# Band matrices of the read columns only, built by a tree of additions; GpSimd's preparation reordered; two small products of layer 2 moved

**Trace summary.** The page is one execution under the profiler, slowest core; times in us unless marked ns, Lnnn a source line. Parts: engine busy times, 40 slices in busy tenths (PEclk is TensorE's granted clock), DMA queues, the critical chain, the costliest instruction groups (busy, mean ns, idle before and its releaser), DMA issues.

```text
span 4268.4 us, 129656 instructions
## 1 busy us (share of the span) xinstructions
PE 4089.7 (96%) x49344; PEld 3153.3 (74%) x49344; DVE 2998.0 (70%) x5336; ACT 2170.3 (51%) x3270; POOL 1407.0 (33%) x1125
## 2 busy tenths in 40 slices
PE   5999999999999997999999999999999999999995
PEld 4999999999999997766666666666666666666662
DVE  7778888888888887566666666666666666666666
ACT  2555555555555553344644644654654554564554
POOL 3111111111111111444443543444443443444441
PEclk7999999999999998999999999999999999999998
DMA  1344444444444443835435535534634534544632
GB/s 42 84 121 124 125 125 125 125 124 125 125 125 125 125 125 98 192 84 129 116 89 134 126 84 122 137 87 109 144 84 115 134 91 108 137 99 98 142 83 69
DMA packets 366300, 486.27 MB, mean 114 GB/s; under 512 B 30048, under 2 KB 292448, under 8 KB 341600
## 3 DMA queue, kind: packets, MB, share of 16 engines
q1 hardware_dynamic: 362928, 484.73, 45.9%
q10 hardware_dynamic: 3248, 0.24, 0.1%
HBM read 350.65 MB, written 134.22 MB: 114 GB/s over the span
## 4 chain that ended last, share of the span: by engine, by line
PE 87%; DVE 6%; ACT 3%; issue 3%; POOL 1%; ACTq 0%; DMA 0%; DVEq 0%; SPq 0%; POOLq 0%
PE bank L853 22%; PE bank L682 19%; PE bank L837 13%; PE bank L674 11%; PE bank L667 8%; PE bank L872 5%; PE bank L890 5%; PE bank L881 4%; DVE gate L1419 1%; PE bank L842 1%; ACT t_gate L1036 1%; DVE split L1379 1%; ACT t_out L1041 1%; DVE t_out L1131 1%; ACT t_gate L1013 1%
## 5 line engine op out<-in xcount | busy, mean ns | idle before, releaser
L853 PE MATMUL bank<-split,w_hi 128*128 128x512 f32 x4608 | 1209.1, 407 | 0.0
L628 POOL TENSOR_TENSOR split<-rawc,split 64x640 fp32r<-64x640 f32 (+1 forms) x512 | 785.4, 1534 | 819.6 <-DVE split L1379 781.1
L853 PEld LDWEIGHTS bank<-split,w_hi 128*128 128x128 f32 x4608 | 833.9, 190 | 189.5 <-issue 19.5
L968 ACT ACTIVATE res<-bank 128x512 f32<-128x512 f32 x1024 | 556.2, 595 | 802.5 <-PE bank L674 802.5
L1390 DVE SCALAR_TENSOR_TENSOR gate<-bank,col_o,t_gate 64x512 f32<-64x512 f32 x512 | 380.7, 744 | 823.7 <-ACT t_gate L1013 765.9
L682 PE MATMUL bank<-t_out,res 128*64 128x68 f32 x24576 | 844.1, 225 | 2.5 <-DVE res L1205 2.5
L674 PE MATMUL bank<-t_out,res 64*128 64x134 f32 x8192 | 835.4, 281 | 3.2 <-DVE res L1187 3.2
L1013 ACT ACTIVATE t_gate<-bank,col_o 64x512 f32<-64x512 f32 x512 | 350.2, 684 | 949.3 <-PE bank L853 944.6
L682 PEld LDWEIGHTS bank<-t_out,res 128*64 128x64 f32 x24576 | 771.3, 137 | 68.3 <-DVE res L1205 2.8
L1187 DVE TENSOR_TENSOR res<-res,bank 128x512 f32<-128x512 f32 x1024 | 658.2, 684 | 197.9 <-ACT res L968 184.1
L674 PEld LDWEIGHTS bank<-t_out,res 64*128 64x128 f32 x8192 | 734.0, 187 | 3.7 <-DVE res L1187 3.6
(11 more groups left out here) (140 smaller groups left out, 3233.9 us busy)
## 6 DMA issues: line engine op xcount, KB each, us to landing
rawc<-l_out SPq DMA_DIRECT2D x192, 576.0 KB, 7.5
res<-in_x SPq DMA_DIRECT2D x256, 256.0 KB, 3.0
l_out<-res SPq DMA_DIRECT2D x256, 256.0 KB, 2.3
stage<-l_out SPq DMA_DIRECT2D x512, 128.0 KB, 2.9
res<-l_out SPq DMA_DIRECT2D x128, 512.0 KB, 6.8
out_y<-t_out SPq DMA_DIRECT2D x256, 256.0 KB, 3.1
rawc<-l_out SPq DMA_DIRECT2D x64, 544.0 KB, 7.2
stage<-in_L_conv_pw_w ACTq DMA_DIRECT2D x4, 32.0 KB, 3.2
```

The costliest lines, as they stand in the source:

```text
L628: pool.tensor_tensor(low, rawc[lanes, slot, half * HALF_ROWS + lo:half * HALF_ROWS + hi, :], low, ALU.subtract).then_inc(split_done, 1)
L853: mm = nc.tensor.matmul(acc[:, :], w_hi[:, t, :], window(slice(0, P), i % 2, t), start=False, stop=(t == 8), skip_group_check=True)
L968: nc.scalar.activation(z[:, par, c, :, :].rearrange("p m u -> p (m u)"), bank[(1, 5)[par] + c][:, :], ACT.Copy, scale=SLOPE).then_inc(z_sc ...
```

**Starting point.**

| | before |
|---|---|
| median of 3 runs | 4269.52 us (4269.36 to 4279.39) |
| profiled execution: own time, span of the trace | 4270.2 us, 4268.4 us |
| mean granted TensorE clock | 0.988 of full speed |
| TensorE products (PE) | 4089.7 us busy, 96% of the span |
| VectorE (DVE) | 2998.0 us, 70% |
| ScalarE (ACT) | 2170.3 us, 51% |
| GpSimd (POOL) | 1407.0 us, 33% |
| chain that ended last | PE 87%, DVE 6%, ACT 3%, issue 3%, POOL 1% |

**Computes.**

```python
# layer 0: both filters are 12 x 12
y = (x + bias).reshape(b * c, 1, h, w)
y = repeat(repeat(y, 2, axis=2), 2, axis=3)
y = conv_same(y, up_filter)
y = where(y >= 0, y, 0.2 * y) * sqrt(2)
y = conv_same(y, dn_filter)
x = y.reshape(n, 1, h, 2, w, 2).mean(axis=(3, 5)).reshape(b, c, h, w)
# layer 1: ln2d normalises over (h, w) for each channel, pw is a 1 x 1 convolution
y = dwconv3(pw(ln2d(x, ln1_w, ln1_b), pw1_w, pw1_b), dw_w, dw_b)
y = y[:, :C] * y[:, C:]
y = y * sigmoid(pw(y.mean(axis=(2, 3)), sca_w, sca_b))
x = x + beta1 * pw(y, pw2_w, pw2_b)
y = pw(ln2d(x, ln2_w, ln2_b), pw3_w, pw3_b)
y = y[:, :C] * y[:, C:]
return x + beta2 * pw(y, pw4_w, pw4_b)
```

**Patch.**

- `band` keeps the 134 + 68 + 68 = 270 columns that the products read, instead of 512. The masks are made over 270 columns, from a new index tile `reach_tap`, and the 13 masks are summed by five additions in place of one reduction. `bands_ready` is raised after each of the two bands; TensorE's first step waits for the first, its second step for the second.
- On GpSimd the spread of the bias goes ahead of the products `tapped`, the sums of the depthwise weights are made in fewer instructions, and the edge masks (`where`) go behind layer 0.
- In layer 1 the product with `wsca` goes from behind the first `conv_block` of an entry to between its `w_lo` and `w_hi` products. The product with `wbd3` goes from ahead of the `conv_block` of slot 12 to behind it, and VectorE's addition of `bias3` from slot 11 to slot 12, behind the two parts of `w3_part`.
- `split_chunk` is cut into two calls of `split_half`, which follow each other as before.

```diff
@@ -91,11 +91,13 @@
...
+        REACH = UP_N + 2 * DOWN_N
+        reach_tap = sb("reach_tap", [P, REACH], I32)
...
-        masked = gate[:, 0:PAIRS * BAND].rearrange("p (t o) -> p t o", t=PAIRS)
+        masked = gate[:, 0:PAIRS * REACH].rearrange("p (t o) -> p t o", t=PAIRS)
...
-        band = t_out[:, :, :, :].rearrange("p a b n -> p (a b n)")[:, 0:2 * BAND].rearrange(
+        band = t_out[:, :, :, :].rearrange("p a b n -> p (a b n)")[:, 0:2 * REACH].rearrange(
             "p (a o) -> p a o", a=2)
...
@@ -516,6 +519,16 @@
         @block.gpsimd
         def _(pool):
+            for k in range(2):
+                lo = UP_N + k * DOWN_N
+                pool.iota(reach_tap[:, lo:lo + DOWN_N], [[-2, DOWN_N]], base=PAD_LO + P * k - 2 * DOWN_AT[k],
+                          channel_multiplier=1).then_inc(reach_index, 1)
+            for half in range(2):
+                pool.wait_ge(reach_index, 2 + half)
+                pool.iota(reach_tap[TILE * half:TILE * half + TILE, 0:UP_N], [[-1, UP_N]],
+                          base=PAD_LO + 1 - UP_AT[half] + P * half, channel_multiplier=2).then_inc(reach_index, 1)
+            pool.wait_ge(reach_index, 4)
             for lo, n, base, step, per_row in ((0, UP, PAD_LO + 1, -1, 2), (UP, P, PAD_LO, -2, 1),
                                                (UP + P, P, P + PAD_LO, -2, 1)):
                 pool.iota(tap_of[:, lo:lo + n], [[step, n]], base=base,
@@ -544,46 +557,36 @@
             prep(nc.gpsimd.tensor_scalar(swap[:, :], diag_of[:, :], float(C), None, ALU.is_equal))
             prep(nc.gpsimd.tensor_scalar(corr[:, :], diag_of[:, :], float(-C), None, ALU.is_equal))
             prep(nc.gpsimd.tensor_tensor(swap[:, :], swap[:, :], corr[:, :], ALU.add))
+            pool.wait_ge(filt_landed, 48)
+            for b in range(1, B):
+                pool.tensor_copy(bias_bc[:, b, :], bias_bc[:, 0, :]).then_inc(bias_spread, 1)
+            if B > 1:
+                pool.wait_ge(bias_spread, B - 1)
             pool.wait_ge(const_landed, 16 * 13)
             for t in range(9):
                 prep(nc.gpsimd.tensor_scalar(tapped[:, t, :], w_nat[:, 0, :, :].rearrange("p a c -> p (a c)"),
                                              dwc[:, t:t + 1], None, ALU.mult))
             pool.sem_inc(taps_ready, 1)
-            def sum_taps(taps):
-                prep(nc.gpsimd.tensor_copy(colsum[:, 0:1], dwc[:, taps[0]:taps[0] + 1]))
-                for t in taps[1:]:
-                    prep(nc.gpsimd.tensor_tensor(colsum[:, 0:1], colsum[:, 0:1], dwc[:, t:t + 1], ALU.add))
-            for n, taps in enumerate(((0, 1, 2), (6, 7, 8), (0, 3, 6), (2, 5, 8), (0,), (2,), (6,), (8,))):
-                sum_taps(taps)
-                prep(nc.gpsimd.tensor_tensor(corr_o[:, n:n + 1], colsum[:, 0:1], col_o[:, 1:2], ALU.mult))
-            prep(nc.gpsimd.tensor_scalar(corr_o[:, 0:4], corr_o[:, 0:4], -1.0, None, ALU.mult))
+            taps = dwc[:, :].rearrange("p (r q) -> p r q", q=3)
+            lines = colsum[:, 0:6].rearrange("p (k n) -> p k n", n=3)
+            for k, of in enumerate((lambda n: taps[:, :, n], lambda n: taps[:, n, :])):
+                prep(nc.gpsimd.tensor_tensor(lines[:, k, :], of(0), of(1), ALU.add))
+                prep(nc.gpsimd.tensor_tensor(lines[:, k, :], lines[:, k, :], of(2), ALU.add))
+            for k in range(2):
+                prep(nc.gpsimd.tensor_scalar(corr_o[:, 2 * k:2 * k + 2], lines[:, k, 0:3:2], col_o[:, 1:2], -1.0,
+                                             ALU.mult, ALU.mult))
+                prep(nc.gpsimd.tensor_scalar(corr_o[:, 4 + 2 * k:6 + 2 * k], taps[:, 2 * k, 0:3:2], col_o[:, 1:2],
+                                             None, ALU.mult))
             for at in (32, 64):
                 prep(nc.gpsimd.tensor_copy(corr_o[:, at:at + 8], corr_o[:, 0:8]))
-            sum_taps(range(9))
-            prep(nc.gpsimd.tensor_tensor(col_o[:, 2:3], colsum[:, 0:1], col_o[:, 1:2], ALU.mult))
-            prep(nc.gpsimd.tensor_tensor(col_o[:, 2:3], col_o[:, 2:3], col_o[:, 0:1], ALU.add))
+            prep(nc.gpsimd.tensor_tensor(colsum[:, 6:7], lines[:, 0, 0:1], lines[:, 0, 1:2], ALU.add))
+            prep(nc.gpsimd.tensor_tensor(colsum[:, 6:7], colsum[:, 6:7], lines[:, 0, 2:3], ALU.add))
+            prep(nc.gpsimd.tensor_scalar(col_o[:, 2:3], colsum[:, 6:7], col_o[:, 1:2], col_o[:, 0:1],
+                                         ALU.mult, ALU.add))
             pool.sem_inc(corr_ready, 1)
-            def where(dst, n):
-                return nc.gpsimd.tensor_scalar(dst, part_of[:, 0:1] if dst.shape[-1] == 1 else part_of[:, :],
-                                               float(n), None, ALU.is_equal)
-            prep(where(edge_top[:, :], 0))
-            prep(where(edge_bottom[:, :], 1))
-            for dst, corners in ((edge_top, (4, 5)), (edge_bottom, (6, 7))):
-                for at, n in zip((0, W - 1), corners):
-                    prep(where(colsum[:, 0:1], n))
-                    prep(nc.gpsimd.tensor_tensor(dst[:, at:at + 1], dst[:, at:at + 1], colsum[:, 0:1], ALU.add))
-            for r in range(BLOCK_ROWS):
-                for s in range(2):
-                    prep(where(edge_cols[:, r, s:s + 1], 2 + s))
-            pool.wait_ge(filt_landed, 48)
-            for b in range(1, B):
-                pool.tensor_copy(bias_bc[:, b, :], bias_bc[:, 0, :]).then_inc(bias_spread, 1)
-            if B > 1:
-                pool.wait_ge(bias_spread, B - 1)
             bias_flat = bias_bc[:, :, :].rearrange("p b c -> p (b c)")
             def separable():
@@ -613,6 +616,18 @@
             by_rank(pool, separable, general)
+            def where(dst, n):
+                return nc.gpsimd.tensor_scalar(dst, part_of[:, 0:1] if dst.shape[-1] == 1 else part_of[:, :],
+                                               float(n), None, ALU.is_equal)
+            prep(where(edge_top[:, :], 0))
+            prep(where(edge_bottom[:, :], 1))
+            for dst, corners in ((edge_top, (4, 5)), (edge_bottom, (6, 7))):
+                for at, n in zip((0, W - 1), corners):
+                    prep(where(colsum[:, 7:8], n))
+                    prep(nc.gpsimd.tensor_tensor(dst[:, at:at + 1], dst[:, at:at + 1], colsum[:, 7:8], ALU.add))
+            for r in range(BLOCK_ROWS):
+                for s in range(2):
+                    prep(where(edge_cols[:, r, s:s + 1], 2 + s))
             pool.memset(split[:, :, :, 0:W + 2:W + 1].bitcast(F32), 0.0).then_inc(pads_zeroed, 1)
             def split_lo(b, c, piece):
@@ -665,14 +680,14 @@
                 slot, pos = kk // 2, 2 * (kk % 2) + m
                 rows, at = slice(TILE * half, TILE * half + TILE), UP_AT[half]
                 return nc.tensor.matmul(bank[0][:, m * UP + at:m * UP + at + UP_N], biased[rows, slot, pos, :],
-                                        band[rows, 0, at:at + UP_N], start=(m == 0 and half == 0),
+                                        band[rows, 0, 0:UP_N], start=(m == 0 and half == 0),
                                         stop=(half == 1), skip_group_check=True)
             def up_cols(half, par, c, m):
                 rows, at = slice(TILE * half, TILE * half + TILE), UP_AT[half]
                 return nc.tensor.matmul(z_bank(par, c)[:, m * UP + at:m * UP + at + UP_N],
-                                        s1[rows, par, m, c * P:(c + 1) * P], band[rows, 1, at:at + UP_N],
+                                        s1[rows, par, m, c * P:(c + 1) * P], band[rows, 1, 0:UP_N],
                                         start=(m == 0 and half == 0), stop=(half == 1), skip_group_check=True)
             def down(acc, data, a, k, start, stop):
@@ -680,7 +695,7 @@
                 at = DOWN_AT[k]
                 for cols in range(0, P, TILE):
                     mm = nc.tensor.matmul(acc[cols:cols + TILE, at:at + DOWN_N], data[:, cols:cols + TILE],
-                                          band[:, a, UP + k * P + at:UP + k * P + at + DOWN_N],
+                                          band[:, a, UP_N + k * DOWN_N:UP_N + (k + 1) * DOWN_N],
                                           start=start, stop=stop, skip_group_check=True)
                 return mm
@@ -702,6 +717,8 @@
                     up_cols(1, bottom, 0, 1).then_inc(s2_done, 1)
                 if live[1]:
+                    if isinstance(g, int) and g == 1:
+                        pe.wait_ge(bands_ready, 2)
                     pe.wait_ge(s1_out, g)
                     if not (isinstance(g, int) and g < 3):
                         pe.wait_ge(z_ready, g * 2 - 4)
@@ -817,7 +834,7 @@
             by_rank(pe, separable, general)
-            def conv_block(b, i):
+            def conv_block(b, i, between):
                 c, j = i // BLOCKS, i % BLOCKS
                 slot, q, n = c % 2, b * CHUNKS + c, b * SLOTS + i
                 if j == 0:
@@ -837,6 +854,7 @@
                             nc.tensor.matmul(CONV_BANKS[(i + half) % 4][:, :], w_lo[lanes, t, :],
```

(69 more changed lines are left out.)

**After the run.** Faster: a run takes 0.54% less time than it did.

| | before | after |
|---|---|---|
| median of 5 runs, in one series | 4272.53 us (4269.36 to 4279.39) | 4250.09 us (4249.14 to 4252.15) |
| ratio, 95% interval | | 0.9946 (0.9935 to 0.9957) |
| profiled execution: own time, span | 4270.2 us, 4268.4 us | 4249.75 us, 4248.0 us |
| mean granted TensorE clock | 0.988 | 0.990 |
| PE / DVE / ACT / POOL busy | 4089.7 / 2998.0 / 2170.3 / 1407.0 us | 4096.1 / 2977.5 / 2172.1 / 1411.5 us |

What follows compares the result with a forecast made beforehand. TensorE was taken to bound both layers, so only its standstills could give time: 4269.5 - 23 (start) - 10 + 1.5 (layer 1) = 4238 us; predicted 4237 us, range 4226 to 4247, chance 0.94 of faster by over 0.3%.

Steps and rivals of the forecast that it cites:

- 23 (start): Start of layer 0: TensorE's first step begins near 25 us instead of 49.77, the second near 30; 23 us off.
- 10 + 1.5 (layer 1): Layer 1: shorter waits for `wbd3` and its successors take 10 us off; the moved `wsca` product adds about 1.5 us.
- GpSimd's first biased images: Start: no longer behind the edge masks, they should come near 24 us, so that step one can start near 25 us.
- The staged weights: Start: they should come near 25 us, about when step one of layer 0 can start.
- two bands end at about 30 us: Start: VectorE's two bands, from 12.15 us on, end at about 30 us instead of 49.7; the first step needs one.
- The term for `wsca`: Layer 1: in its new place the product may wait 0.1 us an entry for the sum, about 1.5 us in all.
- the strongest way to no gain: Layer 1: `wsca` product stalls mid-block 1.5 us in 15 entries while the `wbd3` wait only moves; 4269 us, no separate chance.
- this move gains nothing: Layer 1: moving the product with `wsca` gains nothing, since ScalarE's table load from 4019.60 us sets L872's 20.6 us.

**Why the prediction was wrong.**

The main cause of the gain was forecast: TensorE starts layer 0 earlier. Its first step begins at 30.74 us instead of 49.77, since VectorE's first band takes 10.0 us instead of 18.9 and GpSimd's images come sooner; and with only the moves in layer 1 undone the kernel still takes 4257.75 us against 4272.53 before, in comparison with 4250.09 for the whole change. The forecast was 4237 us with a range of 4226 to 4247, from a sum of 4269.5 - 23 (start) - 10 + 1.5 (layer 1). Against the kernel before, the sum takes 31.5 us off; the two traces differ by 20.4 us: 19.1 off at the start, 4.4 more in layer 0, 0.7 more from there to layer 1's first gating, 8.0 off in layer 1 and 1.6 more at the end. Another 3 us of the miss come from the value that the sum starts from: five runs of the kernel before have a median of 4272.53 us. What was off in the forecast are the sizes of the start's steps and one term that it did not have.

**The start: 23 us forecast, 19.1 measured.** Two steps failed. The first is "GpSimd's first biased images ... should come near 24 us": they let TensorE begin at 30.74 us. The staged weights, forecast near 25, did come at 25.8 us; but TensorE's transposes of GpSimd's sums, which it runs ahead of step one and for which the forecast has no term, ended at 29.3 us. The second is that two bands end at about 30 us: the second was ready at 33.5 us, since its masks took 5.44 us and the first band's 5.78 where 4.5 was forecast, and its additions 5.6 us. TensorE's first products with the second band began at 35.02 us, and at 54.09 us before the change. So GpSimd in time would have gained at most 1.5 us more; the other 2.4 us that are missing lie in the second band.

The forecast gives no working for the 24 us. Before the change GpSimd's two first biasings ran beside VectorE's long reduction, and took 2.13 us (timeline, before):

```profile
38.06 2.13 POOL L595 TENSOR_TENSOR res<-res,rawc 128x512 f32<-128x512 f32 x2 [0.98 <-POOL rawc L584]
38.34 11.32 DVE L1131 TENSOR_REDUCE t_out<-gate 128x512 f32<-128x6656 f32 x1
```

After it, GpSimd's instructions run beside masks and two-input additions, and take longer. In the chain that ended last, after the change (start, duration, what):

```profile
17.38 0.75 POOL gate L567
18.21 2.11 POOL gate L567
...
28.14 2.46 POOL res L598
```

The last of nine equal products took 2.11 us, where their median is 0.74, because VectorE's two long additions ran from 17.99 to 20.92 us; the first biasing, from 28.14 us, fell on the same additions of the second band. With VectorE held idle until the first biasings were done, GpSimd's sums took 4.8 us instead of 6.6, the two biasings 2.04 us instead of 4.21, and TensorE began at 27.94 us. With the product with `wsca` put back and the preparation as changed, the biasings fell beside masks instead of additions and took 2.10 us; TensorE began at 28.99 us, right behind those transposes, and then waited 0.55 us for the second band. With GpSimd's old order put back, TensorE began at 38.80 us although both bands were done at 32.3. So after the change GpSimd ends last ahead of step one, and VectorE's second band lies at most 1.5 us behind it as the next bound. The Trainium skill, page "Advanced Engine Details and Errata", section "GPSIMD Details", says that GpSimd shares a read and a write interface with VectorE and conflicts with its instructions that are in a 2-port mode or have two SBUF inputs. The rows with the additions agree; in which mode the masks run, no run shows.

The edge masks hide behind layer 0, as forecast: they ran from 1641.6 to 1647.4 us, under its last steps.

**Layer 0: no term forecast, 4.4 us lost.** The sum took it for granted that a step lasts as long as before. A step went from 3.1453 to 3.1552 us. With the finished bands written to their old columns it was 3.1457 us, and with two empty columns ahead of the slices of `down`, the bands as close as in the change, 3.1451 us. So it is the starting byte of the slices. Those of `down` began before the change at bytes 1024, 1776, 3072 and 3824 of the tile (column times 4), all multiples of 16; after it at 536, 808, 1616 and 1888, of which the two of the first band are not; with two empty columns at 544, 816, 1632 and 1904, all multiples again. The traces agree product by product: in a step the 32 products with the first band's slices went from 894 to 907 ns, and the 16 with the second band's stayed at 524. The Trainium skill, the same page, section "SBUF Cachelines", gives lines of 16 bytes. That fits the slices of `down`; yet the 134 columns that `up_cols` reads from byte 1080 on are no multiple either, and its products kept their mean of 281 ns. Counted in such lines, an estimate from the page's figure, the 68 columns touch 18 from byte 536 on and 17 from a multiple of 16, and the 134 columns 34 in either case, which would fit both. No run tests this count; what is shown is that the products from bytes 536 and 808 are slower, and that moving the slices removes the cost.

**Layer 1: 10 us off and 1.5 us on forecast, 8.0 us off measured.** The mechanism was right. The product with `wbd3` no longer waits (2.4 us, once, in place of 23.6), and the first product of the feed-forward part waits for `bias3` instead, 14.9 us in 16 entries, about 0.9 us each where 0.6 was forecast. With the product with `wsca` alone put back, the stretch from the first gating to the last took 2450.1 us: against 2461.8 before, the rest of the moves is worth 11.7 us. The term for `wsca` was mis-sized: 1.5 us forecast, spread over the entries, 3.7 us measured. Nearly all of it falls in the one entry where VectorE has statistics to gather ahead of the sum: from the first gating to that of the second entry it took 113.9 us, and 110.4 with the product put back. There TensorE waited 1.83 us and then ran nine products in 3.69 us, in place of 2.38, at a lower granted clock (mean 0.91 over 20 us). The stall that the forecast named as the strongest way to no gain, 1.5 us in each of 15 entries, came in one. The forecast that this move gains nothing held: ScalarE's table load, which was not touched, still comes ahead of the sigmoid, and `wbd2_b` waits for that.

**The end.** From the last gating to the end the change took 1.6 us longer (98.7 us), which no term had. That is within what varies from profile to profile: the kernels that differ from the change only in the preparation or in the places of the bands took 97.2, 95.6, 95.5 and 97.0 us there. So it is not shown to belong to the change.

**What to carry to other kernels.**

When a long instruction is taken off one engine, the start or the stage belongs to the engine that was second, or to what is left of the first close behind it: price both, and price them beside each other's new instructions rather than from old rows. A tile that is packed more tightly changes where its slices begin; where a loop reads them thousands of times, compare the length of one step of the loop before and after, not only the part that was changed. A small product put into the middle of a busy stretch needs its operand to be there in the worst pass, not in the usual one.

**What the runs showed of the hardware that was not expected.**

- Products of 68 columns out of a resident f32 tile depend on where the slice begins: 32 of them took 907 ns from bytes 536 and 808, and 894 ns from bytes 1024 and 1776 or 544 and 816; a step of layer 0 with them took 3.155 us and 3.145 us.
- GpSimd beside a two-input addition of VectorE: 2.11 us for a product that else took 0.74, and 4.21 us for two biasings that took 2.04 with VectorE idle and 2.10 beside its masks. The masks in turn took 7.14 us beside those biasings, and 5.44 without.
- A wait of 1.83 us in the middle of a busy stretch of TensorE was followed by nine products in 3.69 us in place of 2.38, with the granted clock down to a mean of 0.91 over 20 us, and the entry lost 3.5 us, more than the wait. In the kernel with the bands at their old columns the same wait was followed by nine products in 2.37 us at a granted clock of 1.00, and the entry lost 2.1 us.
